# Group products over four PSUM banks instead of two, and one-hot chunks spread over the half

**Trace summary.** One profiled execution on the slowest core, in us unless ns is written; L12 is line 12 of the kernel. 1 busy time (PEld: TensorE's weight loads), 2 busy tenths in 40 slices (PEclk: granted clock), 3 DMA queues, 4 the chain that ended last, 5 costly groups with the idle time before them and its releaser, 6 DMA issues.

```text
span 418.4 us, 8578 instructions
## 1 busy us (share of the span) xinstructions
PE 384.3 (92%) x3176; PEld 371.8 (89%) x3176; DVE 295.1 (71%) x935; ACT 194.7 (47%) x613; POOL 276.3 (66%) x295
## 2 busy tenths in 40 slices
PE   0658689999999999999999999999999999999987
PEld 0648679999899998999899998999899998999977
DVE  5996669908794479917796379926897279935763
ACT  3436434356433753456533653356432654346532
POOL 6777777777777777767777577757777577760000
PEclk9999969999999999999999999999999999999999
DMA  7984423232233123232223122331233121330010
GB/s 213 261 250 140 168 66 90 62 109 52 65 94 114 51 71 89 53 112 57 67 90 117 42 63 66 82 108 45 71 89 112 46 64 53 94 115 1 14 40 1
DMA packets 16720, 36.57 MB, mean 87 GB/s; under 512 B 6103, under 2 KB 8023, under 8 KB 16680
## 3 DMA queue, kind: packets, MB, share of 16 engines
q0 software_dynamic: 9216, 18.89, 17.1%
q1 hardware_dynamic: 7464, 17.15, 13.2%
HBM read 36.01 MB, written 0.01 MB: 86 GB/s over the span
## 4 chain that ended last, share of the span: by engine, by line
PE 73%; DVE 13%; POOL 8%; issue 4%; DMA 1%; ACT 0%; POOLq 0%
PE hot_ps L328 26%; PE dots_ps L367 16%; PE misc_ps L423 14%; POOL emb L301 8%; PE turn_ps L348 7%; DVE onehot L750 7%; DVE dots L725 6%; PE misc_ps L395 3%; PE misc_ps L476 1%; PE misc_ps L409 1%; PE misc_ps L417 1%; PE misc_ps L415 1%; DMA emb<-tbl,index 1%; PE hot_ps L423 1%; PE turn_ps L423 1%
## 5 line engine op out<-in xcount | busy, mean ns | idle before, releaser
L301 POOL DMA_INDIRECT emb<-tbl,index x288 | 275.5, 957 | 98.0 <-issue 84.5
L750 DVE TENSOR_SCALAR onehot<-ids_cast,row_id 125x256 fp32r<-125x256 int32 x536 | 171.6, 381 | 7.3 <-DMA ids_cast<-ids_hot 3.0
L328 PE MATMUL hot_ps<-onehot,hot_hi 125*128 125x256 f32 x512 | 130.5, 293 | 14.7 <-DVE hot_lo L729 14.7
L367 PE MATMUL dots_ps<-embT 128*122 128x104 f32 x1024 | 127.5, 277 | 8.3 <-DVE dots L725 3.2
L367 PEld LDWEIGHTS dots_ps<-embT 128*122 128x122 f32 x1024 | 118.0, 189 | 17.3 <-DVE dots L725 12.3
L328 PE MATMUL hot_ps<-onehot,hot_lo 125*128 125x256 f32 x512 | 126.1, 285 | 0.0
L328 PEld LDWEIGHTS hot_ps<-onehot,hot_hi 125*128 125x128 f32 x512 | 99.2, 194 | 15.4 <-issue 11.7
L328 PEld LDWEIGHTS hot_ps<-onehot,hot_lo 125*128 125x128 f32 x512 | 99.4, 194 | 0.0
L596 ACT ACTIVATE dots<-dots_ps 32x104 f32<-32x104 f32 (+1 forms) x256 | 63.8, 249 | 55.1 <-PE dots_ps L367 52.2
L725 DVE COPY dots<-dots_ps 32x104 f32<-32x104 f32 x256 | 65.5, 256 | 33.7 <-PE dots_ps L367 29.5
L596 ACT ACTIVATE embT<-turn_ps 128x512 f32<-128x512 f32 (+1 forms) x64 | 39.8, 656 | 26.9 <-PE turn_ps L348 26.7
(11 more groups left out here) (105 smaller groups left out, 342.2 us busy)
## 6 DMA issues: line engine op xcount, KB each, us to landing
ids_cast<-ids_hot SPq DMA_DIRECT2D x9, 640.0 KB
emb<-tbl,index POOLq DMA_INDIRECT x288
ids_cast<-ids_hot SPq DMA_DIRECT2D x9, 384.0 KB, 3.7
dots<-tbl SPq DMA_DIRECT2D x3, 448.0 KB
pairs_all<-tbl SPq DMA_DIRECT2D x3, 448.0 KB
dense<-dense_t SPq DMA_DIRECT2D x9, 128.0 KB, 2.0
h<-tbl SPq DMA_DIRECT2D x2, 448.0 KB
h<-w SPq DMA_DIRECT2D x1, 512.0 KB
```

The source lines that it names most:

```text
L301: pool.indirect_dma_start(emb[:, t, n * D:(n + 1) * D], None, tables[table], bass.IndirectOffsetOnAxis(index[:, t, table:table + 1], 0)).t ...
L328: mm = nc.tensor.matmul(out, part[:, c * D:(c + 1) * D], onehot[0:HOT_K, unit, c, :], start=(c == 0 and part is high), stop=(c == HOT_CH - ...
L367: mm = nc.tensor.matmul(out[:, :, 0:COLS], group.rearrange("d s r -> d (s r)")[:, 1:PACKED + 1], group[:, :, 0:COLS], start=True, stop=True)
L750: out = nc.vector.tensor_scalar(onehot[0:HOT_K, n % UNITS, c, :], ids, row_id[0:HOT_K, c:c + 1], None, ALU.is_equal)
```

**Timings so far.**

| what | value |
|---|---|
| median of three runs | 420.53 us |
| profiled execution, its own time | 420.72 us |
| its span in the trace | 418.4 us |
| TensorE busy, matmul | 384.3 us (92%) |
| VectorE busy | 295.1 us (71%) |
| ScalarE busy | 194.7 us (47%) |
| GpSimd busy | 276.3 us (66%) |
| mean granted TensorE clock | 0.988 |
| halves 1 to 5 begin on TensorE at | 67.42, 115.17, 162.98, 210.77, 258.56 us |
| `gram(0, 1)` begins at | 57.05 us |
| `gram(7, 1)` begins at, first transpose of the end at | 392.41, 403.24 us |

**Reference program.**

```python
e = jnp.stack([tbl_0[ids[:, 0]], ..., tbl_25[ids[:, 25]]], axis=1)   # 2048 x 26 x 128
sd = jnp.einsum('bfd,bd->bf', e, dense)
ss = jnp.einsum('bfd,bgd->bfg', e, e)
pairs = ss[:, iu, ju]                          # the 325 pairs above the diagonal
h = jnp.concatenate([dense, sd, pairs, dense], axis=1)
h = jnp.maximum(h @ W_top1 + b_top1, 0.0)      # 607 -> 512
h = jnp.maximum(h @ W_top2 + b_top2, 0.0)      # 512 -> 256
y = h @ W_top3                                 # 256 -> 1
```

**Patch.** Group products rotate over four banks: the two of the look-ups and the two that they had. A bank is waited for four uses back instead of two, and the first two pairs of look-ups of a half wait until the last group products in their banks have been emptied. The chunks made ahead stay 24 in number, but are placed otherwise in halves 1 to 7: eight right behind the last look-up, four before the group products of tile 0, four among them, four among the transposed copies and four among the group products of tile 1, where sixteen were. In half 0 twelve stand behind VectorE's first transposed copy of tile 1 and eight among the group products of tile 1.

```diff
--- before.py
+++ after.py
@@ -170,6 +170,8 @@
         END_LAYER2, END_LAYER3 = [ps[:, 0:HALF] for ps in turn_ps], misc_ps[0]
         END_H1, END_H2, END_Y = 2, 5, 6
 
+        DOTS_PS = hot_ps + dots_ps
+
         block = ctx.enter_context(nc.Block())
 
         def rows(slot, first, count):
@@ -182,7 +184,7 @@
             return dots[32 * s:min(32 * s + 32, PACKED), :, at:at + 4]
 
         def dots_bank(b, s):
-            v = dots_ps[b % 2][32 * s:min(32 * s + 32, PACKED), :].rearrange("p (g c) -> p c g", g=4)
+            v = DOTS_PS[b % 4][32 * s:min(32 * s + 32, PACKED), :].rearrange("p (g c) -> p c g", g=4)
             return v[:, s * 32:s * 32 + COLS, :]
 
         jobs = [(n % RAW, HOT_K, HOT_CH * D, hot_hi[:, n, :], hot_lo[:, n, :]) for n in range(NH)]
@@ -316,6 +318,9 @@
                 b = n // 2
                 if n % 2 == 0:
                     pe.wait_ge(hot_in, HB * k + b + 1)
+                if k and n in (0, 2):
+                    pe.wait_ge(dots_v, 2 * GB * k - 3 + n // 2)
+                    pe.wait_ge(dots_a, 2 * GB * k - 3 + n // 2)
                 if first:
                     pe.wait_ge(split_lo, n + 1)
                 pe.wait_ge(onehot_ready, NH * k + n + 1)
@@ -359,11 +364,12 @@
                 pe.wait_ge(hot_in, HB * (k + 1) + 2)
                 for b in range(GB):
                     u = t * GB + b
-                    pe.wait_ge(dots_v, 2 * GB * k + u + 1)
-                    pe.wait_ge(dots_a, 2 * GB * k + u + 1)
+                    if u >= 4 or k:
+                        pe.wait_ge(dots_v, 2 * GB * k + u - 3)
+                        pe.wait_ge(dots_a, 2 * GB * k + u - 3)
                     for m in range(4):
                         group = embT[:, t, 4 * b + m, :, :]
-                        out = dots_ps[b % 2][0:PACKED, m * 128:(m + 1) * 128].rearrange("p (s c) -> p s c", s=SPG)
+                        out = DOTS_PS[b % 4][0:PACKED, m * 128:(m + 1) * 128].rearrange("p (s c) -> p s c", s=SPG)
                         mm = nc.tensor.matmul(out[:, :, 0:COLS], group.rearrange("d s r -> d (s r)")[:, 1:PACKED + 1],
                                               group[:, :, 0:COLS], start=True, stop=True)
                     mm.then_inc(dots_full, 1)
@@ -386,8 +392,8 @@
             def back(q, i):
 
                 if i == 0:
-                    pe.wait_ge(dots_v, 2 * GB * (q + 1) + 2)
-                    pe.wait_ge(dots_a, 2 * GB * (q + 1) + 2)
+                    pe.wait_ge(dots_v, 2 * GB * (q + 1))
+                    pe.wait_ge(dots_a, 2 * GB * (q + 1))
                 back_into(misc_bank(q, BACK + i), i).then_inc(misc_full, 1)
 
             def back_into(ps, i):
@@ -520,8 +526,8 @@
                 half(k, False)
 
 
-            pe.wait_ge(dots_v, 2 * GB * NHALF + 2)
-            pe.wait_ge(dots_a, 2 * GB * NHALF + 2)
+            pe.wait_ge(dots_v, 2 * GB * NHALF)
+            pe.wait_ge(dots_a, 2 * GB * NHALF)
             misc_drained(NHALF - 1, 0)
             for i, ps in enumerate(END_BACK):
                 back_into(ps, i).then_inc(end_full, 1)
@@ -811,16 +817,20 @@
                 if first:
                     split(TJ)
                     dve.wait_ge(s_ids, 16)
-                stage_next(k, 0)
-                if not first:
-                    for i in range(2):
-                        h1_lo_out(q, i)
+                    stage_next(k, 0)
                 dve.wait_ge(s_cast[0], 16 * (k + 2))
                 dve.wait_ge(hot_done, NH * (k + 1))
                 if first:
                     split(TJ + 1)
-                dots_out(k, 0, {3: lambda: split(TJ + 2)} if first else {2: lambda: h1_lo_out(q, 2), 3: lambda: h1_lo_out(q, 3)},
-                         {b: (b - 4, 1) for b in range(4, GB)})
+                    dots_out(k, 0, {3: lambda: split(TJ + 2)}, {b: (b - 4, 1) for b in range(4, GB)})
+                else:
+                    one_hot_ahead(0, 8)
+                    stage_next(k, 0)
+                    for i in range(2):
+                        h1_lo_out(q, i)
+                    one_hot_ahead(8, 4)
+                    dots_out(k, 0, {2: lambda: h1_lo_out(q, 2), 3: lambda: h1_lo_out(q, 3)},
+                             {b: (8 + b, 1) for b in range(4, GB)})
                 if first:
 
                     dve.wait_ge(s_raw[jobs[FOLD][0]], landed(jobs[FOLD][0], FOLD))
@@ -830,7 +840,7 @@
                     if TURNS[GR + g] == "v":
                         turn_copy(dve, copy, k, 1, g)
                         if g == 1:
-                            one_hot_ahead(4, 4)
+                            one_hot_ahead(*((4, 12) if first else (16, 4)))
                             dense_lo_out(k)
                 stage_next(k, 1)
                 if first:
@@ -838,15 +848,14 @@
                     dve.wait_ge(split_lo, NJ)
 
                     nc.vector.memset(pairs[:, :, MERGED + CPAIRS:POS], 0.0)
-                dots_out(k, 1, {}, {b: (8 + 2 * b, 2) for b in range(GB)})
+                dots_out(k, 1, {}, {b: (16 + b, 1) for b in range(GB)} if first else {b: (20 + b // 2, 1) for b in range(1, GB, 2)})
                 if not first:
                     result(q)
 
 
             nc.vector.memset(rows(0, SLOTS, ROWS - SLOTS), 0.0).then_inc(hot_in, 1)
             nc.vector.memset(rows(1, SLOTS, ROWS - SLOTS), 0.0).then_inc(hot_in, 1)
-            nc.vector.memset(ids_sb[:, 2 * NHALF:, :], 0).then_inc(dots_v, 2)
-            nc.vector.memset(scrap[:, 0:1], 0.0).then_inc(dots_a, 2)
+            nc.vector.memset(ids_sb[:, 2 * NHALF:, :], 0)
             nc.vector.memset(scrap[:, 1:2], 0.0).then_inc(misc_v, 1)
             nc.vector.memset(scrap[:, 2:3], 0.0).then_inc(misc_a, 1)
             dve.wait_ge(s_rowid, 1)
```

**Effect.** New time over old: 0.960, so faster.

The changed kernel takes 403.56 us, the median of four runs (402.89 to 405.46), against 420.02 us for the kernel before, the median of the three runs told above and a fourth. The ratio is 0.960 with a 95% interval of 0.952 to 0.967. The profiled execution is the slowest of the four (405.46 us, a span of 403.4 us), so the two spans differ by 15.0 us where the medians differ by 16.5 us.

The account below looks back on a forecast made before the run. TensorE was taken to be paced by the emptying of two group-product banks. Six middle halves (12.6 us), the last half (0.4 and 3.0 us) and half 0 (0.9 us) sum to about 17 us: 403.5 us, between 400.5 and 408.5 us.

Parts of the forecast that it names:

- this mechanism: Group products: TensorE is paced by whoever empties the two banks; the two runs save about 0.4 and 1.7 us a half.
- GpSimd as the engine close behind that would not bind: Gathers: about 45.1 us a half against a new period of 45.7 us; starting ahead, expected not to bind.
- The saving of a middle half: Both group-product runs of a middle half: 2.1 us off 47.8 us, 12.6 us over six halves.
- a bank was priced at 0.87 us: Second group-product run: TensorE's own 8 x 0.87 = 7.0 us, above VectorE's about 5.8 us there.
- Half 0 went the other way: Half 0: VectorE's last transposed copy 2.5 us later, against 3.4 us less in the run; 0.9 us off.
- The step that failed: Half 0's group-product run: 3.4 us less in a run that took 10.4 us.
- The end: Closing transposes: their wait for VectorE, 10.8 us after the run began, becomes about 7.8 us, 3.0 us off.
- The last half before that: Last half, ahead of the closing transposes' gain: 0.4 us saved.
- That GpSimd sets the new half: Every half: GpSimd's gathers would swallow anything saved beyond 2.7 us a half; expected not to bind, no chance given.
- The prediction's own product: GpSimd's half: a gather every 0.96 + 0.30 us, 36 in a half, put at about 45.1 us.
- That a TensorE without pauses loses granted clock: TensorE's 384 us: five per cent less clock costs 19 us, some 422 us in the end; called unlikely.

**Why the prediction was right in its total, and where its terms missed.**

**The main cause.** The kernel takes the batch in eight halves. In each, TensorE makes the group products in two runs of eight PSUM banks, one run for each tile of samples, and VectorE and ScalarE empty the banks; VectorE also makes one-hot chunks for the next half. TensorE no longer waits while the group products are emptied. That had cost 0.6 us in the run of tile 0 and 1.9 us in the run of tile 1, in every half: the runs took 7.40 and 8.70 us and now take 6.81 us each, 0.85 us a bank, and a half fell from 47.79 to 45.33 us. Over halves 1 to 6 this is 14.9 us of the 15.0 us between the two profiled spans. The prediction named this mechanism, and GpSimd as the engine close behind that would not bind; both held. The forecast was 403.5 us, the median is 403.56 us; that the two are so close is luck, as what follows shows.

**The saving of a middle half was under-sized.** It was put at 2.1 us and is 2.46 us. The step: a bank was priced at 0.87 us, between 0.85 us for one bank and 2.65 us for three in the chain of waits. Even those three banks held waits; free of them a bank takes 0.85 us. Over six halves that made 2.3 us.

**Half 0 went the other way.** The forecast had 2.5 us lost on twelve chunks ahead of VectorE's last transposed copy, 3.4 us won in the group products behind it, 0.9 us off in all. The loss came out near: they began 2.70 us later (59.75 against 57.05 us), of which 1.82 us went away when only half 0's chunks were put back (57.93 us). The gain did not come. The eight banks take 10.0 us, not 7.0 us, since TensorE does the first of them at the lower clock level (granted 0.50, so 1.2 GHz). It had waited 3.86 us for a gather and 3.06 us for that copy just before. The stretches of the changed kernel, of which the granted clock is the third number from the end:

```profile
56.00:57.00 1.00, 0.48 (x3) 0.20 (x2) 1.00 (x4) 0.47 (x2) 0.87 (x1) 1.00 0.24 66
59.75:61.00 1.25, 1.25 (x6) 1.25 (x7) 0.70 (x3) 0.00 (x0) 1.13 (x1) 0.50 0.50 157
...
64.00:65.00 1.00, 1.00 (x7) 1.00 (x6) 0.34 (x1) 0.00 (x0) 0.92 (x1) 0.50 0.26 66
...
66.00:67.00 1.00, 1.00 (x12) 1.00 (x11) 0.55 (x3) 0.50 (x2) 0.69 (x2) 1.00 0.20 45
```

The same place in the kernel before:

```profile
57.05 3.62 PE dots_ps L367 x16
```
```profile
57.05:60.70 3.65, 3.65 (x18) 3.65 (x19) 1.92 (x7) 0.93 (x4) 2.74 (x4) 0.52 0.27 80
```

The step that failed took all 10.4 us of that run before the change for VectorE's doing, when its first two banks had taken 3.62 us: that was TensorE at 1.2 GHz (granted 0.52), which no bank cures, 1.9 us above the 1.7 us of two banks at the full clock. The other 1.3 us are new: behind the wait of 3.06 us the low level lasted into the next two banks, which took 2.98 us (59.75 to 63.38 to 66.37 us). Half 1 began 2.36 us later, not 0.9 us earlier. The Trainium skill, TensorE: Matmul & The Clock Gate, "Part 1: The HAM clock gate", says that the throttled state is the default and that activity releases it; the trace agrees, with 0.50 granted behind the wait of 3.06 us and 1.00 again from 66 us on. With only half 0's chunks put back where they were, the kernel took 401.12 us: half 1 began 3.25 us earlier (66.53 against 69.78 us) and half 2 began at 113.24 us instead of 115.02 us, so the move in half 0 cost 1.8 us in that pair of traces. It is not the whole 3.25 us since VectorE, with sixteen chunks among its drains, then holds up the first transpose of the dot products by 1.04 us.

**The end.** 3.0 us were expected from the closing transposes and 2.63 us came. VectorE empties the last bank 8.2 us after the last run began, where 7.8 us had been reckoned. The last half before that gave 0.56 us, where 0.4 us had been put. Behind the last matmul the profiled run lost 0.7 us that the forecast did not hold; the other traces of four banks do not show it.

**So the total agrees better than its terms.** Half 0 was 3.3 us worse than forecast, the middle halves 2.3 us better, and the profiled run is itself the slowest of four. That errors of this size nearly cancelled was luck.

**Which part did it.** Both parts cure the same wait and do not add up. With four banks alone the kernel took 411.08 us and a half 45.93 us; with the chunks moved alone 409.74 us and 46.08 us; the kernel before took 419.18 us beside them. Of the 2.46 us of a half the banks alone give 1.86 us: TensorE runs at its floor of 6.82 us a run, but what VectorE still has to empty holds up the first transpose of the dot products, and the other 0.60 us (45.93 - 45.33) go there. The chunks alone give 1.71 us: the second run falls to 6.99 us, but the first stays at 7.39 us, where other work of VectorE stands between its drains. The rule in the Trainium skill, Perfetto Trace Analysis, "Optimizing Tensor Performance", that independent matmul groups should rotate through PSUM banks so that emptying one overlaps the next, agrees with this trace as far as the floor of 6.81 us goes.

**The rivals.** That GpSimd sets the new half, as 36 gathers 1.25 us apart make 45.0 us of its 45.33 us, falls: with one gather in 18 left out from half 1 on, the half was 45.32 us and the kernel took 403.76 us. The prediction's own product was off: 36 times 0.96 + 0.30 us is 45.4 us, not 45.1 us, and would have allowed 2.4 us a half where 2.46 us came; the gathers start 1.25 us apart. That a TensorE without pauses loses granted clock did not happen either: it was 1.00 from 70 to 387.5 us, with TensorE busy for 316.71 of 317.50 us. The three slices of the page below nine tenths all lie before 71 us, where TensorE still waits.

**What to carry to other kernels.**

More banks let the producer run ahead of an engine that empties them, but they only put off the wait, to the first instruction that needs everything emptied, if that engine has more to do than its time allows there; moving its other work into its idle time takes the wait away. Price each part alone as well as both together, since they may cure the same wait. Before a slow stretch is put down to a neighbour, read the granted clock of that very stretch, and in a first or last stage count what stands ahead of the producer anew, as its idle times are not those of the middle stages.

**What the runs showed of the hardware that had not been expected.**

The longer pauses of TensorE cost more than their length here. Behind the wait of 3.06 us in half 0 of the changed kernel the granted clock was 0.50 for some 6 us, and two banks took 3.63 us instead of 1.69 us. With four banks alone a wait of 3.20 us before the closing transposes was followed by the same level from about 392.5 to 396 us. In the kernel before, a wait of 2.71 us for a gather stood ahead of a stretch of it too (0.50 from 54.4 us, 1.00 again from 61 us). The many short waits of the kernel before among its group products, which lengthened the second run of half 3 by 1.9 us in all, did not bring it down: it was 1.00 throughout that half. Why a wait of 3.06 us was followed by some 6 us of it, and one of 3.20 us by some 3 us, stays open.
